# Routing moved from a stage of its own into the cross attention's loop, and experts that begin on two pieces of weights

## The diff under test

The routing stage is gone. In each turn of the cross attention's loop the four tiles of the turn before are routed: ScalarE takes the exponentials, Pool finds the two choices by comparing all pairs of the eight probabilities and keeps a running count by expert, TensorE adds the counts over the tokens of a tile, VectorE copies the places out, and Pool works out the slots and issues the eight scatters of the group. The last group follows after the last turn. The first turn stands outside the loop, like the last. In the experts' stage the table is loaded first, two of expert 0's sixteen pieces of weights are split ahead of the first matmul, and the other fourteen during its first block of tokens.

```diff
@@ -898,12 +932,18 @@
         def turns(eng, front, middle, tail):
 
             front(0)
-            with eng.Fori(0, steps - 1) as j:
+            middle(0)
+            tail(0, True)
+            with eng.Fori(1, steps - 1) as j:
                 middle(j)
                 tail(j, True)
             middle(steps - 1)
             tail(steps - 1, False)
 
+        def has_group(j):
+
+            return not isinstance(j, int) or j > 0
+
         @block.sync
         def _(sp):
             def load(j):
@@ -929,6 +969,7 @@
             turns(sp, load, lambda j: None, tail)
             for c in chains:
                 sp.wait_ge(stored[c], ONE + 32 * steps)
+            sp.wait_ge(choices_out, 16 + 16 * TOPK * NT)
 
         @block.gpsimd
         def _(pool):
@@ -945,6 +986,8 @@
                     wait_apart(pool, stored[c], 32 * j, sm["passed_pool"])
                     pool.tensor_tensor(res[c][:], ctx_in[c][:], t["act"][:, bass.ds(TPB * n, TPB), :],
                                        ALU.add).then_inc(sm["ctx_res"], 1)
+                if has_group(j):
+                    route_choose(j - 1)
 
             def tail(j, ahead):
                 for c in chains:
@@ -954,8 +997,13 @@
                     pool.wait_ge(sm["gve"], ONE + n + 1)
                     pool.tensor_tensor(grstd[:, c:c + 1], gve[:, c:c + 1], t["half"][:], ALU.pow)\
                         .then_inc(sm["grstd"], 1)
+                if has_group(j):
+                    route_place(j - 1)
                 if ahead:
+                    wait_apart(pool, sm["h_lo"], CB * j + CB, sm["passed_pool"])
                     front(j + 1)
+                if has_group(j):
+                    scatter(j - 1, range(2))
                 for c in chains:
                     n = CB * j + c
                     pool.wait_ge(sm["moments"], ONE + TPB * (n + 1))
@@ -964,8 +1012,106 @@
                     pool.wait_ge(sm["eps"], ONE + n + 1)
                     pool.tensor_tensor(rstd[:, c, :], ve[:, c, :], t["half"][:].to_broadcast([P, TPB]),
                                        ALU.pow).then_inc(sm["rstd"], 1)
-
+                if has_group(j):
+                    scatter(j - 1, range(2, TOPK * GT))
+
+            count = [0]
+
+            def link(g, i):
+                count[0] += 1
+                i.then_inc(sm["linked"], 1)
+                wait_apart(pool, sm["linked"], LINKS * g + count[0], sm["passed_pool"])
+
+            TT, TS = pool.tensor_tensor, pool.tensor_scalar
+
+            def fold(g, x, out, last=None):
+
+                n = x.shape[1]
+                a = half[:, 0:4 * n].rearrange("p (n e) -> p n e", e=4)
+                b = half[:, 4 * n:6 * n].rearrange("p (n e) -> p n e", e=2)
+                link(g, TT(a, x[:, :, 0:4], x[:, :, 4:8], ALU.add))
+                link(g, TT(b, a[:, :, 0:2], a[:, :, 2:4], ALU.add))
+                link(g, TT(out, b[:, :, 0], b[:, :, 1], ALU.add))
+
+            def of_tiles(ap, g):
+                return ap[:, :, bass.ds(GT * g, GT)]
+
+            def constants():
...
+            def route_choose(g):
+
+
+                count[0] = 0
+                square = [P, GT, E, E]
+                other, own = prb[:].unsqueeze(2).to_broadcast(square), prb[:].unsqueeze(3).to_broadcast(square)
+                wait_apart(pool, sm["route_exp"], GT * (g + 1), sm["passed_pool"])
+                link(g, TT(exsum[:], exsum[:], minus[:].to_broadcast([P, GT]), ALU.pow))
+                link(g, TT(prb[:], ex[:], exsum[:].unsqueeze(2).to_broadcast(W), ALU.mult))
+                link(g, TT(pair[:], other, own, ALU.subtract))
+                link(g, TT(pair[:], pair[:], least[:].unsqueeze(1).to_broadcast(square), ALU.add))
+                link(g, TS(pair[:], pair[:], 0.0, None, ALU.is_gt))
+                fold(g, pair[:].rearrange("p a e o -> p (a e) o"), rank[:].rearrange("p a e -> p (a e)"))
+                TS(hot[:, 0, :, :], rank[:], 0.0, None, ALU.is_equal)
+                link(g, TS(hot[:, 1, :, :], rank[:], 1.0, None, ALU.is_equal))
+                TT(chosen[:], hot[:, 0, :, :], hot[:, 1, :, :], ALU.add)
+                link(g, pool.tensor_copy(cum[:, 0, :], acc[:]))
+                for a in range(1, GT):
+                    link(g, TT(cum[:, a, :], cum[:, a - 1, :], chosen[:, a - 1, :], ALU.add))
+                TT(acc[:], cum[:, GT - 1, :], chosen[:, GT - 1, :], ALU.add).then_inc(sm["chosen"], 1)
+                link(g, TT(pick[:], hot[:], prb[:].unsqueeze(1).to_broadcast(KW), ALU.mult))
+                wait_apart(pool, choices_out, 16 + 16 * TOPK * GT * g, sm["passed_pool"], start=0)
+                fold(g, pick[:].rearrange("p k a e -> p (k a) e"),
+                     ch_val[:, :, :, 1].rearrange("p k a -> p (k a)").bitcast(F32))
+                link(g, pool.tensor_copy(ch_val[:, :, :, 0],
+                                         ti[:, bass.ds(GT * g, GT)].unsqueeze(1).to_broadcast([P, TOPK, GT])))
+
+            def route_place(g):
+                wait_apart(pool, sm["placed"], g + 1, sm["passed_pool"])
+                link(g, TS(kept[:], place[:], float(CAP), None, ALU.is_lt))
+                TT(hot[:], hot[:], kept[:].unsqueeze(1).to_broadcast(KW), ALU.mult)
+                link(g, TT(pick[:], place[:].unsqueeze(1).to_broadcast(KW), ecd[:, :, bass.ds(GT * g, GT), :], ALU.add))
+                link(g, TT(pick[:], pick[:], hot[:], ALU.mult))
+                fold(g, pick[:].rearrange("p k a e -> p (k a) e"), slotf[:].rearrange("p k a -> p (k a)"))
+                link(g, TT(slotf[:], slotf[:], of_tiles(dump[:], g), ALU.add))
+                link(g, pool.tensor_copy(ch_slot[:], slotf[:]))
+                assert count[0] == LINKS, count
+
+            def scatter(g, some):
+                for i in some:
+                    k, a = i // GT, i % GT
+                    pool.indirect_dma_start(io["table"][:, :], bass.IndirectOffsetOnAxis(ch_slot[:, k, a:a + 1], 0),
+                                            ch_val[:, k, a, :], None).then_inc(choices_out, 16)
+
+            constants()
+            pool.wait_ge(sm["empty"], ONE + 2)
+            pool.dma_start(io["table"][0:SLOTS, :].rearrange("(a b) o -> a (b o)", b=P),
+                           empty[:].rearrange("a b o -> a (b o)")).then_inc(choices_out, 16)
             turns(pool, front, middle, tail)
+            route_choose(steps - 1)
+            route_place(steps - 1)
+            scatter(steps - 1, range(TOPK * GT))
 
         @block.scalar
         def _(act):
@@ -1008,6 +1154,8 @@
                         act.wait_ge(sm["neg_max"], ONE + NTT * n + i + 1)
                         act.activation(prob[c][:, i, :], bank[c][SCORE_BANK[i]][:], ACT.Exp, bias=nmx[:, c, i:i + 1],
                                        accum_out=rsum[:, c, i:i + 1]).then_inc(sm["exp"], 1)
+                    if c == 0 and has_group(j):
+                        route_exp(j - 1)
                 for c in chains:
                     n = CB * j + c
                     for i in range(NTT):
@@ -1043,7 +1191,15 @@
                     act.activation(lgT[c][:], bank[c][0][0:E, 0:TPB * P].rearrange("e (u n) -> e u n", u=TPB),
                                    ACT.Copy).then_inc(sm["lgT_kept"], 1)
 
+            def route_exp(g):
+                act.wait_ge(sm["logits_kept"], ONE + CB * g + CB)
+                wait(act, sm["chosen"], g)
+                for a in range(GT):
+                    act.activation(ex[:, a, :], lg[:, a, :], ACT.Exp, bias=lgmx[:, a:a + 1],
+                                   accum_out=exsum[:, a:a + 1]).then_inc(sm["route_exp"], 1)
+
             turns(act, front, middle, tail)
+            route_exp(steps - 1)
 
         @block.vector
         def _(dve):
@@ -1138,6 +1294,8 @@
                     dve.wait_ge(sm["gsq"], ONE + n + 1)
                     dve.tensor_tensor(gvar[:, c:c + 1], gmv[:, c, 1:2], gsq[:, c:c + 1], ALU.subtract)\
                         .then_inc(sm["gvar"], 1)
+                if has_group(j):
+                    placed(j - 1)
                 for c in chains:
                     n = CB * j + c
                     dve.scalar_tensor_tensor(prob[c][:, 1, :], prob[c][:, 0, :], gmv[:, c, 0:1], t["gamma"][:],
@@ -1186,14 +1344,24 @@
                         dve.wait_ge(sm["x3_hi"], ONE + TPB * n + u + 1)
                         dve.tensor_tensor(R3[c][:, 2 + u, :], bank[c][u][:], f32(R3[c][:, u, :]),
                                           ALU.subtract).then_inc(sm["x3_lo"], 1)
+                wait(dve, sm["route_exp"], GT * j)
                 for c in chains:
                     n = CB * j + c
                     wait_apart(dve, sm["logits"], n + 1, sm["passed_dve"])
-                    dve.tensor_copy(t["logits"][:, bass.ds(TPB * n, TPB), :],
+                    dve.tensor_reduce(lgmx[:, TPB * c:TPB * c + TPB],
+                                      bank[c][1][:, 0:TPB * E].rearrange("p (u e) -> p u e", u=TPB), AX.X, ALU.max,
```

(116 more changed lines are left out.)

9 lines of the change are left out of this document (2 added, 7 removed).

## The computation

```python
x = x + attn(layernorm(x))                      # x: 16 x 256 x 512, causal, 32 heads, 8 key heads
x = x + xattn(layernorm(x), ctx)                # latent 128, softmax over 512, normalised over (latent, T)
x = x + ffn(layernorm(x))                       # 8 experts, 2048 hidden, top 2

# ffn, S = 4096 tokens, E = 8, K = 2, C = 1280
probs = softmax(xr @ Wg)
gate_vals, expert_idx = top_k(probs, K)
flat_e = expert_idx.reshape(-1)
oh = one_hot(flat_e, E)
pos = sum((cumsum(oh, axis=0) - 1) * oh, axis=1)
kept = pos < C                                  # a choice past an expert's capacity is dropped
dispatch_mask = full((E, C), sentinel).at[flat_e, where(kept, pos, C)].set(slot, mode='drop')
combine_weights = (gate_vals * kept.reshape(S, K)).T
dispatched = xr[dispatch_mask.reshape(-1) % S].reshape(E, C, d)
h = relu(einsum('ecd,edf->ecf', dispatched, w1))
expert_out = einsum('ecf,efd->ecd', h, w2)
out = combine_weights * expert_out put back at each token, summed over k
```

## Where the time went without the edit

| | before |
|---|---|
| runs, us | 3097.79, 3100.88, 3101.97 |
| median, us | 3100.88 |
| profiled execution, us | 3099.93 |
| its span, us | 3098.2 |
| TensorE matmul busy, us | 2804.7 (91%) |
| VectorE busy, us | 1327.8 (43%) |
| ScalarE busy, us | 887.2 (29%) |
| Pool busy, us | 846.1 (27%) |
| mean granted TensorE clock, share of full | 0.955 |

### Its profile

One profiled execution on the slowest core, in us unless ns is written; L12 is line 12 of the kernel. 1 busy time (PEld: TensorE's weight loads), 2 busy tenths in 40 slices (PEclk: granted clock), 3 DMA queues, 4 the chain that ended last, 5 costly groups with the idle time before them and its releaser, 6 DMA issues.

```text
span 3098.2 us, 46522 instructions
## 1 busy us (share of the span) xinstructions
PE 2804.7 (91%) x16538; PEld 2355.9 (76%) x16538; DVE 1327.8 (43%) x2273; ACT 887.2 (29%) x1637; POOL 846.1 (27%) x1123
## 2 busy tenths in 40 slices
PE   6989999997787740799999999999999999999998
PEld 6855555476676630699999999999999999999997
DVE  6756777577888862113213213223223223223111
ACT  1126666623444422112112112112112112112110
POOL 4546777512222317201111110110210210210110
PEclk9999999998988965799999999999999999999999
DMA  3102222341212114203203213212112212122110
GB/s 103 41 2 39 46 46 46 60 112 46 81 42 80 61 39 106 66 20 105 79 25 109 73 45 95 66 58 88 60 59 85 64 65 86 55 72 82 37 48 20
DMA packets 97119, 194.60 MB, mean 63 GB/s; under 512 B 22126, under 2 KB 23822, under 8 KB 96848
## 3 DMA queue, kind: packets, MB, share of 16 engines
q1 hardware_dynamic: 75168, 131.85, 14.8%
q0 software_dynamic: 21808, 60.65, 6.3%
HBM read 148.77 MB, written 38.94 MB: 61 GB/s over the span
## 4 chain that ended last, share of the span: by engine, by line
PE 59%; issue 2%; DMA 1%; DVE 0%; POOL 0%; ACT 0%; SPq 0%; DVEq 0%; POOLq 0%
PE ex_hid L1709 29%; PE ex_acc L102 9%; PE ex_acc L103 9%; PE ex_acc L104 9%; PE ex_xb L1679 1%; DMA ex_raw<-in_w_tiles_dram 1%; DVE ex_w_l L1611 0%; ACT ex_w_h L1580 0%; DVE ex_w_l L1614 0%; DMA ex_ys<-xn_dram,ex_rows_in 0%; POOL out_dram L1561 0%; SPq L1507 0%; DMA ex_ys<-slot_table_dram 0%; ACT ex_w_h L1582 0%; DVE ex_ys L1622 0%
## 5 line engine op out<-in xcount | busy, mean ns | idle before, releaser
L1630 DVE SCALAR_TENSOR_TENSOR ex_h0l<-ex_hid,ex_h0h 128x640 fp32r<-128x640 f32 x128 | 105.6, 825 | 690.5 <-ACT ex_h0h L1589 683.2
L1630 DVE SCALAR_TENSOR_TENSOR ex_h1l<-ex_hid,ex_h1h 128x640 fp32r<-128x640 f32 x128 | 105.6, 825 | 613.8 <-ACT ex_h1h L1589 562.6
L1589 ACT ACTIVATE ex_h0h<-ex_hid 128x640 fp32r<-128x640 f32 x128 | 90.3, 706 | 739.0 <-PE ex_hid L1709 726.5
L1589 ACT ACTIVATE ex_h1h<-ex_hid 128x640 fp32r<-128x640 f32 x128 | 90.3, 706 | 737.7 <-PE ex_hid L1709 705.4
L652 DVE TENSOR_REDUCE at_nb<-at_ring 128x2 f32<-128x512 f32 (+1 forms) x384 | 246.9, 686 | 121.7 <-PE at_ring L758 121.7
L1525 POOL COPY ex_gi<-ex_slot_gather 128x1 int32 (+1 forms) x84 | 16.4, 196 | 904.9 <-PE ex_xb L1679 896.7
L102 PE MATMUL ex_acc<-ex_w_h,ex_h1h 128*128 128x512 f32 x640 | 254.8, 398 | 0.0
L102 PE MATMUL ex_acc<-ex_w_h,ex_h0h 128*128 128x512 f32 x640 | 253.4, 396 | 0.0
L103 PE MATMUL ex_acc<-ex_w_l,ex_h0h 128*128 128x512 f32 x640 | 250.3, 391 | 0.0
L103 PE MATMUL ex_acc<-ex_w_l,ex_h1h 128*128 128x512 f32 x640 | 250.2, 391 | 0.0
L104 PE MATMUL ex_acc<-ex_w_h,ex_h1l 128*128 128x512 f32 x640 | 249.8, 390 | 0.0
(11 more groups left out here) (271 smaller groups left out, 5980.0 us busy)
## 6 DMA issues: line engine op xcount, KB each, us to landing
ex_raw<-in_w_tiles_dram SPq DMA_DIRECT2D x256, 256.0 KB
x_in<-in_x_dram SPq DMA_DIRECT2D x32, 256.0 KB
act<-at_raw SPq DMA_DIRECT2D x128, 64.0 KB
at_recb<-o_rec_dram SPq DMA_DIRECT2D x16, 512.0 KB
k<-in_x_dram SPq DMA_DIRECT2D x32, 256.0 KB, 2.7
cx_ctx<-in_ctx_dram SPq DMA_DIRECT2D x16, 512.0 KB
out_dram<-cx_res SPq DMA_DIRECT2D x16, 512.0 KB
xn_dram<-cx_prob SPq DMA_DIRECT2D x16, 512.0 KB
```

Of the source, the lines that this page charges most:

```text
L1589: act.activation(h[f % 2][0][:], hid[:, :, 0:HB], ACT.Relu).then_inc(sm["h_hi"], 1)
L1630: dve.scalar_tensor_tensor(h[f % 2][1][:], hid[:, :, 0:HB], 0.0, f32(h[f % 2][0][:]), ALU.max, ALU.subtract).then_inc(sm["h_lo"], 1)
```

## Expected

Where the change acts, it took one serial path with TensorE idle as the bound. 3100.9 us, less 78 on that path, plus 17 in the loop, gave 3040 us; range 3020 to 3064 in 8 cases of 10.

## On the chip

Faster: a run takes 2.3% less time than it did.

The changed kernel takes 3027.22 us (median; 3024.19 to 3027.57) against 3099.34 us before, 72.1 us less. The ratio is 0.9768, with an interval of 0.9754 to 0.9783. Its profiled execution took 3024.19 us, with a span of 3022.5 us against 3098.2, 75.7 us less.

What follows compares the result with a forecast made beforehand.

Steps and rivals of the forecast that it cites:

- the main term: Serial stretch from routing's begin to first expert matmul: from 128.9 us to about 50.5, some 78 us less.
- the term for the loop: Cross attention's loop, seven turns: gives back 2.5 us a turn, 17 us in all.
- the exponentials: Behind the loop, for the last group: exponentials, prefix matmul and copy together add an estimated 4 us.
- Pool's chain of routing for the last group: Behind the loop: 26 chained Pool operations on 4 to 256 elements, 0.3 to 0.8 us each, 13 us in sum.
- the eight scatters: Behind the loop, the last group's scatters on Pool: 8 x 1.34 = 10.7 us.
- from them to the reading of the table: Behind the loop: the scatters' landing and the stage change take about 5 us.
- from the table to the first matmul: Start of the experts, table to first matmul: stays 17.8 us.
- two pieces keep the weights off the path: Ahead of the first expert matmul: splitting two pieces instead of sixteen keeps weights off the serial path.
- splitting the other fourteen inside expert 0 costs no wait: Inside expert 0: fourteen pieces split as the later experts already do, no new wait expected.
- Pool's placing of the group and two scatters: Each turn before the moments: about 5 us plus 2.7 overrun Pool's free 6.66 by 1 or more; VectorE waits.
- The way to the slower side: Loop: doubled Pool chain makes TensorE wait for the chosen mask, 12 us a turn, 84 us, about 3107; slower 0.03.

## Looking back

### Why the prediction came out as it did

The prediction said 3040 us, between 3020 and 3064; the kernel takes 3027.2 us. The direction, the main term and the range held; the gain of 72 us was forecast as 61, because the term for the loop was mis-sized: 17 us lost were forecast for the cross attention's stage, and 3.4 were measured.

**The main cause is the serial stretch between the last router logits and the first expert matmul, in which TensorE has next to nothing to do. It went from 130.5 to 52.1 us.** Before, it held 23 us of routing for all 32 tiles and 64 scatters that Pool issued one by one, 1.34 us each. After, it holds one group of four tiles and eight scatters. The prediction made it 78 us less, and it is 78.3 less. Its parts: the exponentials 1.5 us (forecast 4, with prefix matmul and copy, which both ran beside Pool's chain), Pool's chain of routing for the last group 14.4 us (13) and 0.8 from there to the first scatter, the eight scatters 10 us (10.7), from them to the reading of the table 7.2 us (forecast 5, with a landing and a change of stage), and from the table to the first matmul 18.3 us (17.8). The parts missed by up to 2.5 us and the misses cancelled, which is luck; that only the last group's work stays behind the loop is not.

**That gain needs both halves of the change.** With the experts' half alone, two pieces of weights ahead and the routing left where it was, the kernel took 3094.3 us against 3097.0: the scatters still set the start, and before the change the weights had been split in their shadow. With the routing moved and all sixteen pieces still split first, it took 3064.9 us, 31 us less than the kernel before and 38 more than the changed one. The prediction had said that two pieces keep the weights off the path and that splitting the other fourteen inside expert 0 costs no wait. TensorE's waits from the first expert matmul on are 3.4 us, 3.1 before, so this held.

**The step that failed is the loop's cost, taken as 2.5 us a turn and 17 us in all.** Measured, the stage as a whole is 3.4 us longer: +6.9 at the opening, -4.5 in the seven turns, +0.9 in the last. Three things were not as the prediction had them.

- It expected Pool's placing of the group and two scatters to last past the point at which VectorE has the mean and variance for the layer norm (the moments), by 1 us or more, and VectorE to wait for the reciprocal deviation that Pool makes of them. That wait came, but only where TensorE was not the later one. In a turn with a granted clock of 1.00, Pool took up the moments 1.9 us after VectorE had them and VectorE waited 1.39 us. Where the clock fell on the way there, VectorE waits for g, a product of the attention that comes from TensorE by way of ScalarE, and the late Pool is hidden. The sum of these waits over seven turns conceals it, 3.8 us against 4.2 before, because before the change each turn had one of 0.6 us.
- It did not see that work put in front of Pool's subtractions moves them away from VectorE's. In the kernel before, they ran beside two kinds of VectorE instruction with two inputs in SBUF, which took 1812 and 1114 ns on average; in the changed kernel these take 746 and 689 ns, 3.0 us less a turn. With only a wait put into the kernel before that keeps the two apart, they fell to 746 and 685 ns and the time by 5.7 us (ratio 0.998, 0.9971 to 0.999). In the changed kernel the placing does it from the second turn on: without the new wait the time was 3028.1 us. From the group variance to the normalisation, at a clock of 1.00, the kernel before takes 15.45 us, with the collision removed 14.00, and the changed kernel 15.45: the late Pool costs what the removed collision gives back.
- It had no term for the opening. The first of VectorE's two first subtractions, for which TensorE waits, took 8.93 us, 1.33 before, while four 128 x 1024 operations of Pool ran beside it. With Pool held until VectorE was through, it took 1.22 us and TensorE began 9 us earlier. The kernel took 3020.9 us, a ratio of 0.9757 against 0.9768, so the gain in time itself is not clear of noise.

From the group variance to the normalisation the routing itself therefore costs 1.45 us where the clock stays at 1.00, and about 0.1 us where it falls to 0.95. Over seven turns, where neither collision is left, it is 341.6 us against 334.9, about 1 us a turn; but these are single executions with granted clocks of 0.90 and 0.93, so this size is rough. Why the seven turns came out 4.5 us shorter stays open: turns at like clocks are equally long, 49.49 us before and 49.51 after with about 1.00, 0.66 and 0.90 granted in three parts of the turn, and what moved the moments at which the clock falls was not found.

The way to the slower side that the prediction named, a Pool chain twice as long that makes TensorE wait for the chosen mask, did not come: after choosing the experts of its group, Pool still sat idle for 5.3 us or more before each group variance, and TensorE's waits in the loop name no wait for the mask.

### What to carry to other kernels

A serial stretch with TensorE idle is worth its whole length, but its parts shade each other: list what would set its end next (here weights behind scatters), and change both at once, since either half alone brought 3 or 31 us of the 72. Work given to an idle Pool is to be priced by what it runs beside: find VectorE's instructions with two inputs in SBUF, and order Pool's large reads behind them. One wait did that in each of two kernels; it took 5.7 us off one, and in the other TensorE began the stage 9 us earlier. And compare a turn with a turn at the same granted clock: summed over the loop, a wait that had grown to 1.4 us in some turns looked like none.

### What the runs showed of the hardware that was not expected

At the opening VectorE was held through several Pool instructions and not only one: the first of its subtractions started at 728.86 us, lasted 8.93 us, and ended 1.1 us after the last of four Pool operations in a row, while Pool ran at its full pace (4.65 us for two). In the kernel before, the same two VectorE instructions met the same four Pool operations 2.1 us into the first, took 1.33 and 3.39 us, and Pool was the slower one (5.66 us for two, singly 2.35, 3.35, 3.37 and 2.38 us): neither was held for more than one instruction of the other. The Trainium skill, page "SBUF — State Buffer", section "Who interferes with whom", says that issue order decides who blocks; by its section "SBUF: two separate sides" the one that starts first has the pair for its whole instruction. Pool did start first in both kernels, but the hold measured after the change spans four of its instructions, and the measurement decides. What decides between the two outcomes, with Pool first in both, was not tried.

A scatter of 128 rows cost Pool 1.34 us on average in the kernel before, with weights arriving beside it, and 1.27 us in the same kernel with the loading of the weights put behind the scatters.
